# Moving two steps inside a slot of a pipelined edge pass: the sum of the destination logits, and the third tile sum

**Profile.** The page is one execution under the profiler, slowest core; times in us unless marked ns, Lnnn a source line. Parts: engine busy times, 40 slices in busy tenths (PEclk is TensorE's granted clock), DMA queues, the critical chain, the costliest instruction groups (busy, mean ns, idle before and its releaser), DMA issues. The chain is left out here.

```text
span 4743.2 us, 81121 instructions
## 1 busy us (share of the span) xinstructions
PE 3506.1 (74%) x14500; PEld 2577.2 (54%) x14501; DVE 3105.8 (65%) x10779; ACT 2538.0 (54%) x7448; POOL 2768.1 (58%) x2900
## 2 busy tenths in 40 slices
PE   0067877658888887788876888866888887588884
PEld 0045555436666666566654656644666665466663
DVE  7757777767767676555554555566666666756556
ACT  0047777437777776455543555524665664255553
POOL 0057777347666660777754777725666662177773
PEclk8577777778888888677777777778888888877776
DMA  4454444356655551444436444446655653444444
GB/s 175 155 149 122 121 122 121 90 160 185 167 164 166 165 165 39 118 119 119 119 104 174 120 118 119 119 140 197 175 165 168 169 165 97 99 120 118 120 118 135
DMA packets 330822, 650.07 MB, mean 137 GB/s; under 512 B 70969, under 2 KB 199322, under 8 KB 330202
## 3 DMA queue, kind: packets, MB, share of 16 engines
q0 software_dynamic: 155168, 467.51, 36.1%
q1 hardware_dynamic: 165344, 172.72, 12.2%
q10 hardware_dynamic: 10202, 8.69, 0.5%
HBM read 590.86 MB, written 57.78 MB: 137 GB/s over the span
## 5 line engine op out<-in xcount | busy, mean ns | idle before, releaser
L1001 POOL DMA_INDIRECT e_rows<-dram_rows_table,e_idx x2640 | 2652.5, 1005 | 1362.7 <-issue 671.4
L1216 PE MATMUL e_ps_sum<-e_rows,e_onehot 128*128 128x260 f32 (+3 forms) x7040 | 2476.4, 499 | 20.9 <-DVE e_rows L1112 15.2
L1216 PEld LDWEIGHTS e_ps_sum<-e_rows,e_onehot 128*128 128x128 f32 x7040 | 1588.1, 244 | 374.7 <-issue 38.8
L1283 ACT ACTIVATE e_rows<-e_rows 128x64 f32<-128x64 f32 (+3 forms) x5500 | 1614.5, 378 | 10.7
L1131 DVE TENSOR_TENSOR acc<-acc,e_ps_sum 128x520 f32 (+3 forms) x1320 | 675.5, 512 | 675.0 <-PE e_ps_sum L1216 543.8
L1267 ACT ACTIVATE e_onehot_T<-onehot_nodes 128x1024 bf16 (+1 forms) x330 | 348.7, 1057 | 834.4 <-PE e_ps_er L1195 805.1
L1288 ACT ACTIVATE e_rho<-e_ps_rho 128x1 f32<-128x1 f32 (+2 forms) x330 | 57.0, 173 | 660.8 <-PE e_ps_rho L1228 660.8
L1195 PE MATMUL e_ps_er<-e_er_parts,e_onehot_T 128*128 x2640 | 202.6, 176 | 238.9 <-DVE e_er_edge L1041 215.6
L1250 PE MATMUL e_ps_chain<-ident,e_links 1*128 1x1 f32 (+2 forms) x660 | 135.8, 274 | 303.7 <-DVE e_top L1081 303.5
L1250 PEld LDWEIGHTS e_ps_chain<-ident,e_links 1*128 1x128 f32 (+2 forms) x660 | 106.9, 202 | 450.9 <-DVE e_top L1081 450.2
L1112 DVE TENSOR_TENSOR e_rows<-e_rows 128x512 f32<-128x512 f32 (+1 forms) x660 | 348.8, 566 | 0.0
(11 more groups left out here) (156 smaller groups left out, 3483.2 us busy)
## 6 DMA issues: line engine op xcount, KB each, us to landing
e_rows<-dram_rows_table,e_idx POOLq DMA_INDIRECT x2640
e_bytes_in<-dram_onehot SPq DMA_DIRECT2D x330, 128.0 KB
e_pens<-dram_pen SPq DMA_DIRECT2D x1265, 8.0 KB
dst_bcast<-dram_dst_local SPq DMA_DIRECT2D x55, 256.0 KB, 3.7
ea_in<-in_edge_attr SPq DMA_DIRECT2D x4, 3136.0 KB, 11.2
dram_rows_table<-n_tb SPq DMA_DIRECT2D x75, 128.5 KB, 2.7
dram_x_mid<-n_x_out SPq DMA_DIRECT2D x75, 128.0 KB, 2.2
n_in_x<-dram_x_mid SPq DMA_DIRECT2D x75, 128.0 KB, 2.5
```

Of the source, the lines that this page charges most:

```text
L1001: nc.gpsimd.indirect_dma_start(out=rows[r][:, s, 0:L.row], out_offset=None, in_=io[f"rows{n}"][:, :], in_offset=bass.IndirectOffsetOnAxis( ...
L1216: mm = nc.tensor.matmul(ps_sum[k % sum_bufs][:, 512 * h:512 * h + HALF], onehot[:, q, s, :], rows[r][:, s, HALF * h:HALF * (h + 1)], start ...
L1283: m = nc.scalar.activation(R[:, s, h * D:(h + 1) * D], R[:, s, h * D:(h + 1) * D], ACT.Copy, scale=R[:, s, F + h:F + h + 1])
```

**Old kernel.**

- time, median of 3 runs: 4739.98 us
- profiled execution: time, span: 4745.03 us, 4743.2 us
- busy PE, DVE, ACT, POOL: 74%, 65%, 54%, 58%
- granted TensorE clock, mean: 0.78
- stretch within pass 2: 790.00 us: PE 622.68, DVE 555.54, ACT 527.53, POOL 498.14 us busy
- stretch within pass 5: 750.00 us: PE 598.18, DVE 507.65, ACT 416.22, POOL 441.67 us busy
- one slot of pass 2 (first sum's add of one slot to that of the next, 1601.95 to 1616.12): 14.17 us
- one slot of pass 5 (3508.75 to 3522.34): 13.59 us

**Computes.**

```python
hh = (x @ W).reshape(n, H, D)
s_src = jnp.einsum('nhd,hd->nh', hh, a_src)
s_dst = jnp.einsum('nhd,hd->nh', hh, a_dst)
scores = leaky_relu(s_src[src] + s_dst[dst])
m = segment_max(scores, dst); e = jnp.exp(scores - m[dst])
denom = segment_sum(e, dst); alpha = e / denom[dst]
out = segment_sum(hh[src] * alpha[:, :, None], dst)
```

**Modification.** On VectorE, `destination_logits` (a reduction of three PSUM parts into `er_edge`) is called right after `tile_maxima`, rather than just ahead of `exponents`, and the drain between it and `exponents` goes. On TensorE, the third sum, `sums(2)`, is issued right after `sums(1)`, ahead of the wait for the maxima and their transpose back; before, it stood behind that transpose and behind `pick_destination_logits`. No operation is added or resized.

```diff
@@ VectorE's slot
                     source_logits(c, 0)
                 if c.within(0):
                     tile_maxima(c)
+                    destination_logits(c)
                 if c.at_least(1):
                     messages(u, r, 0, 4)
                 if c.within(0):
@@
                     messages(u, r, 4, 8)
                     add(u, 1, blocks[1])
                 if c.within(0):
-                    destination_logits(c)
-                    v.drain()
                     exponents(c)
                 if c.within(1):
                     source_logits(c, 1)
@@ TensorE's slot
                 if c.at_least(1):
                     sums(1)
+                    sums(2)
                 if c.within(0):
                     pe.wait_ge(*st["top_sb"].at(g + 1))
                     if c.at_least(1):
@@
                 if c.within(1):
                     pick_destination_logits(c, 1)
-                if c.at_least(1):
-                    sums(2)
-                if c.within(1):
                     turn_source_logits(c, 1)
                 if c.at_least(1):
                     sums(3)
```

**Effect.** Run time stayed within half a per cent, up by 0.49%.

The change made the kernel slower: 4765.23 us (4760.37 to 4768.12) against 4739.98, a ratio of 1.0049, 95% interval 1.0035 to 1.0064. The profiled execution has a span of 4763.4 us, 20.2 more than before, and a mean granted TensorE clock of 0.762 against 0.78.

What follows compares the result with a forecast made beforehand. GpSimd's gathers were taken to bound the narrow passes, mutual waits of VectorE and TensorE the wide ones. Wide gains of 72 + 88 = 160 us, less 15 us for slower sums, gave 4595 us, 4560 to 4660.

Steps and rivals of the forecast that it cites:

- That the third sum finishes early and that VectorE's wait for it goes: Wide passes: nearly all of VectorE's wait for the third sum goes, 1.8 us in pass 2, 2.7 us in pass 5.
- That 15 us cover the slower sums: Wide passes: 15 us taken off the 160 us gain for slower sums where TensorE now idles ahead of the turn.
- That the wait removed was the order's to remove: Wide passes: VectorE's waits of 2.08 and 2.96 us would nearly go with the new order, net 1.3 and 1.6 us a slot.
- That the reduction itself only moves within VectorE's loop: VectorE's loop: the destination-logit reduction only changes its place there; no gain or cost of its own was given.
- That nothing happens in the four narrow passes: First, third, fourth and sixth passes: GpSimd's gathers set the pace, so no effect was expected.
- The delay of the transpose back: Wide passes: behind the third sum's second half, it ends about 0.5 us (pass 2) to 1.1 us (pass 5) late.
- The strongest way to the other side: Wide passes: third sum, held by tile 5, delays the transpose 2.9 us; slots grow 0.4 us, 4784 us; slower given 0.05.

**Why the prediction was wrong.**

The prediction was 4595 us, 4560 to 4660, from a gain of 1.3 and 1.6 us a slot in the wide passes (those with 520 accumulator columns, the second and the fifth) and none in the other four. Measured: 4765 us, 0.5% slower than before.

**Main cause.** The third tile sum was put ahead of the transpose of the maxima, for which VectorE waits, and in each slot that leaves TensorE idle 1.2 to 1.6 us in one piece ahead of the next turn of the source logits; behind this gap the clock falls from its upper to its lower level (2.4 and 1.2 GHz) for part of the slot (1.00 just ahead of the gap in a slot of the second pass, 0.50 behind it), the mean granted clock of a pass is 0.66 to 0.84, and a sum in the wide passes takes up to 3.6 us where it takes 2.02 at the full clock. Undoing TensorE's part of the change alone took the kernel from 4765 to 4541 us; filling the gap with three useless matmuls, the order of the change untouched, took it to 4558 us. Each of the two removes the loss, so the loss comes from both together: the order and the clock that it brings. What fixes the pace, 13.65 us a slot in both wide passes and 10.25 in three of the narrow ones, stays open; at it the clock falls about once in each slot.

**That the third sum finishes early and that VectorE's wait for it goes: right.** VectorE waited 2.08 us for it in a slot of the second pass and 2.96 us in one of the fifth; after the change it doesn't wait at all, and the scans start 2.47 us after the exponents (1613.51 less 1611.04) instead of 4.50 us (1616.73 less 1612.23).

**That 15 us cover the slower sums: this is the term that failed.** The forecast took 160 us off for the waits in the wide passes and gave 15 us back for slower sums where TensorE now idles; so it foresaw the idle time ahead of the turn, but not its price. Behind it the fourth sum takes 3.27 us in the second pass and 3.62 us in the fifth, and since the small matmul with the ends of the tiles stands behind that sum, VectorE waits 1.05 and 1.33 us for it. With the gap filled the wide passes took 1280.5 us rather than 1455.8: 175 us, not 15. Part of these 175 us is clock that the kernel before already lacked (0.86 and 0.88 there, 0.84 and 0.81 after the change, 0.99 and 1.00 filled). In all the wide passes gained 23.6 us where 145 were forecast. The Trainium skill (TensorE: Matmul & The Clock Gate, section "What's actually happening") says that the slow clock is the default state and that activity releases it; the trace agrees, as the fifth pass went from 0.81 to 1.00 when only work was added.

**That the wait removed was the order's to remove: wrong as well.** The 2.96 us wait was read as the cost of the sum's place. It was largely the cost of its clock: in the kernel before, with filling matmuls that kept the clock at 1.00 for some 20 slots of the fifth pass, the old order took 11.97 us a slot with a wait of 1.21 us for the third sum, and 13.65 us with a wait of 2.90 us once the clock had fallen to 0.87. The changed order at a clock of 1.00 took 11.68 us. So at the full clock the change is worth about 0.3 us a slot there (from runs on two chips), where 1.6 were predicted, and the clock goes with 1.68. How the two share the gain in the second pass was not settled; the filling did not keep the clock up there in the old order.

**That the reduction itself only moves within VectorE's loop, a term without a price of its own: wrong.** The forecast gave the gain to the sum's early place. Moved alone, with TensorE's order left, the reduction took 208.8 us off the wide passes; the sum moved alone took off 26.8 us, and both together 23.6.

**That nothing happens in the four narrow passes: wrong.** They lost 41.2 us together, more than the wide ones gained (23.6 us). The forecast took GpSimd's gathers, 10.04 us a slot, for the bound, which was right for three of them (the third, fourth and sixth) in the kernel before; but the loop of VectorE and TensorE was not far below it. The delay of the transpose back, counted for the wide passes, was left out here. It made VectorE wait 1.24 us in a slot of the third pass, the loop grew to 10.25 us a slot in these three, and it became the bound: VectorE's wait for gathered rows in its source-logit copies fell from 68.6 us to 22.1. With TensorE's order put back the four passes took 2212.3 us again (2207.9 before, 2249.1 after), with VectorE waiting 0.14 us a slot for the transpose in the third pass rather than 1.21, at a clock of 0.71. With the changed order kept and the gap filled (clock 0.78 there) they took 2217.6 us, though VectorE still waited 0.66 us a slot for the transpose in the third pass: at this clock the loop fits within the pace of the gathers again. The loss thus needs the held transpose and the low clock together.

**The strongest way to the other side** was named: the sum holds the transpose back, 4784 us. The direction was right, and the transpose was held back: VectorE waited for it 0.69 us a slot in the second pass and 1.17 us in the fifth, close to the 0.5 and 1.1 us that the forecast itself had counted, and 0.78 to 1.21 us in the narrow ones. But not by the full 2.9 us for want of a message tile (that wait was 0.53 us in a slot of the second pass), and the wide passes did not grow, as it said: the loss came in the narrow ones. That 4784 lies near the measured 4765 us is in good part luck.

**What the change could have been.** The reduction of the destination logits moved alone, TensorE's order left, took 4541 us, 4.3% below before: TensorE then refills the destination logits at once, and the third sum falls into the 1.5 us in which VectorE forms the exponents. In the wide passes that run also has a clock of 0.93 to 0.94, so its gain of 209 us there is order and clock in one; they were not taken apart. With the sum moved as well and the gap filled, at a clock of 0.99 to 1.00, the wide passes took 1280.5 us against its 1270.6: no run shows that moving the sum gains anything beyond the reduction's move.

**What to carry to other kernels.**

When long matmuls and short ones that another engine waits for share TensorE, list TensorE's gaps before and after a reordering: a gap closed in one place opens in another, and work is best put where the other engine is busy with what TensorE needs next, not just as early as its inputs allow. Price each term with durations at both clock levels, and ask which level the stretch will have after the change. When slots of different work take the same time, look at whether the clock falls once in each. A stage bound by one engine is only safe for a change if the loop behind it has more slack than the change adds.

**What the runs showed of the hardware.**

Three matmuls that compute nothing useful, in a gap of 1.2 to 1.6 us in each slot, made the whole kernel 4.4% faster (4558 us against 4765). One pass of one program can run at two lasting paces: 18 slots at 11.97 us with a granted clock of 1.00, then, after a short passage, 13.65 us a slot at 0.87, with no difference in the work. And slots can keep step with the clock: at 10.25 and at 13.65 us a slot, in passes with different work, the clock fell 39 to 41 times in 40 slots.
